# Twelve expert tiles between the last attention groups, and a second table for the other 27

**Trace summary.** One profiled execution on the slowest core, in us unless ns is written; L12 is line 12 of the kernel. 1 busy time (PEld: TensorE's weight loads), 2 busy tenths in 40 slices (PEclk: granted clock), 3 DMA queues, 4 the chain that ended last, 5 costly groups with the idle time before them and its releaser, 6 DMA issues.

```text
span 306.4 us, 6452 instructions
## 1 busy us (share of the span) xinstructions
PE 258.2 (84%) x1845; PEld 219.4 (72%) x1846; DVE 208.6 (68%) x446; ACT 183.6 (60%) x507; POOL 166.9 (54%) x120
## 2 busy tenths in 40 slices
PE   5988879999999999999998987410799999999950
PEld 4533758778787887787886867310699999999950
DVE  1531397897998989979989598180167777777740
ACT  2646266686685866767747241410478888888830
POOL 3003629369098596795985957741035555555550
PEclk9999799999999999999999999755599999999995
DMA  6930010100101103002010020244323343443310
GB/s 181 428 159 19 2 35 0 36 1 2 34 0 38 69 2 122 3 0 72 0 54 17 1 71 17 104 121 104 72 70 97 89 104 102 95 103 103 96 24 0
DMA packets 17285, 20.27 MB, mean 66 GB/s; under 512 B 2982, under 2 KB 14186, under 8 KB 17008
## 3 DMA queue, kind: packets, MB, share of 16 engines
q1 hardware_dynamic: 13680, 12.78, 15.1%
q0 software_dynamic: 2784, 6.33, 6.0%
q10 hardware_dynamic: 800, 0.90, 1.0%
HBM read 12.48 MB, written 7.97 MB: 67 GB/s over the span
## 4 chain that ended last, share of the span: by engine, by line
PE 36%; POOL 31%; issue 20%; DVE 4%; ACT 3%; DMA 2%; POOLq 1%; SPq 0%; ACTq 0%; DVEq 0%
POOL qk L348 13%; PE bank L579 12%; POOL av L365 11%; PE ps_zl L585 8%; POOL expert_rows L374 6%; PE bank L585 4%; PE bank L415 3%; PE bank L406 3%; DMA expert_rows<-rows,pos 2%; PE ps_e L574 2%; POOL qk L356 1%; PE bank L434 1%; PE ps_zl L510 1%; DMA zin<-expert_rows 1%; POOLq L337 1%
## 5 line engine op out<-in xcount | busy, mean ns | idle before, releaser
L348 POOL TENSOR_TENSOR qk<-kext 128x1792 f32<-128x1792 f32 x16 | 55.3, 3455 | 24.6 <-ACT kext L685 24.6
L393 POOL DMA_INDIRECT out_dram<-x2s,oid x39 | 38.3, 983 | 52.6 <-DVE x2s L1065 52.6
L406 PE MATMUL bank<-identg,av 128*128 128x128 f32 x512 | 60.4, 274 | 7.2 <-POOL av L365 4.8
L406 PEld LDWEIGHTS bank<-identg,av 128*128 128x128 f32 x512 | 56.2, 140 | 13.5 <-POOL av L365 6.7
L365 POOL TENSOR_TENSOR av<-e,kext 128x2048 f32<-128x2048 f32 x8 | 34.5, 4308 | 39.8 <-ACT e L709 39.8
L929 DVE TENSOR_TENSOR av<-ps_e,kext 128x2048 f32<-128x2048 f32 x24 | 54.8, 2282 | 0.2 <-ACT ps_e L703 0.2
L579 PE MATMUL bank<-zt,w1t 128*128 128x128 f32 x312 | 43.3, 284 | 0.7 <-ACT zt L790 0.7
L1054 DVE TENSOR_TENSOR av<-bank,b1t 128x512 f32<-128x512 f32 x39 | 27.0, 692 | 21.3 <-PE bank L579 21.3
L579 PEld LDWEIGHTS bank<-zt,w1t 128*128 128x128 f32 x312 | 39.7, 199 | 1.4 <-ACT zt L790 1.4
L374 POOL DMA_INDIRECT expert_rows<-rows,pos x32 | 31.3, 977 | 14.3 <-issue 8.4
L406 PEld LDWEIGHTS bank<-identg,qk 128*128 128x128 f32 x256 | 30.3, 147 | 6.1 <-issue 4.2
(11 more groups left out here) (137 smaller groups left out, 476.9 us busy)
## 6 DMA issues: line engine op xcount, KB each, us to landing
rest<-expert_rows SPq DMA_DIRECT2D x39, 65.0 KB
zin<-expert_rows SPq DMA_DIRECT2D x39, 64.0 KB
w1s<-in_w_dram SPq DMA_DIRECT2D x1, 2048.0 KB, 7.6
w2s<-in_w_dram SPq DMA_DIRECT2D x1, 2048.0 KB, 12.1
x_in<-in_xT_dram SPq DMA_DIRECT2D x7, 256.0 KB, 2.7
expert_rows<-tail SPq DMA_DIRECT2D x5, 129.0 KB, 4.2
out_dram<-x2s,oid POOLq DMA_INDIRECT x39
expert_rows<-tail ACTq DMA_DIRECT2D x4, 129.0 KB, 4.7
```

What stands on the lines that cost most here:

```text
L348: gp.tensor_tensor(dst, q, qo, ALU.mult).then_inc(s_qk_sb, 1)
L393: gp.indirect_dma_start(out_rows, bass.IndirectOffsetOnAxis(ap=oid[u][:, 0:1], axis=0), orow[u], None, bounds_check=T - 1, oob_is_err=Fals ...
L406: return mm(dst, src, ident, is_transpose=True, start=start, stop=stop)
```

**Timings so far.**

| what | value |
|---|---|
| median of 3 runs | 305.06 us (304.83 to 306.33) |
| profiled execution, its own time | 308.15 us |
| its span | 306.4 us |
| TensorE busy | 258.2 us (84%) |
| VectorE busy | 208.6 us (68%) |
| ScalarE busy | 183.6 us (60%) |
| GpSimd busy | 166.9 us (54%) |

**Computes.**

```python
x = x + attn(cond(x, cond_512))                      # modulated map, scan over the tokens
z = cond2(x, cond_512)                               # attention over heads, per token
x_flat = z.reshape(-1, 128)                          # 4096 tokens
probs = softmax(x_flat @ gate_w)
idx, wt = argmax(probs), max(probs)
for e in range(8):
    h = gelu(x_flat @ w1[e] + b1[e])                 # 128 -> 512
    y = h @ w2[e] + b2[e]                            # 512 -> 128
    out += where(idx == e, wt, 0) * y
return x + out
```

**Patch.** After five groups at least 2560 rows are placed, of which at most 8 x 127 lie in tiles that are not full, so at least twelve tiles are full. VectorE lists twelve such tiles from the counts after five groups, and SyncE loads their rows once five groups are scattered. The steps of the first six tiles stand between those of the last groups, those of the next six after them, with the second table (the other 27 tiles) computed between them. All blank rows are written by SyncE between the loads, the PSUM space of the tiles moves to other banks, and ScalarE swaps its activation table to Gelu and back.

```diff
+    EG, EARLY = 5, 12
+    LATE = NS - EARLY
+    assert EG * GT - NE * (P - 1) > (EARLY - 1) * P
...
         def table_entry(kind, i, engine, most):
-            return nc.values_load(tab[0:1, kind, bass.ds(i, 1)], engines=(engine,), min_val=0, max_val=most,
+            entry = tab_e[0:1, kind, i:i + 1] if isinstance(i, int) and i < EARLY else tab_l[0:1, kind, bass.ds(i - EARLY, 1)]
+            return nc.values_load(entry, engines=(engine,), min_val=0, max_val=most,
...
+            sp.wait_ge(s_etab_sb, 1)
+            sp.wait_ge(s_scat, 16 * EG * G)
             r = [first_row(0, u) for u in range(3)]
...
+            load_rest(1, 1, first_row(1, 1))
+            sp.wait_ge(s_tail_row, 1)
+            tails(0)
...
+            load_rest(3, 1, first_row(3, 1))
+            sp.wait_ge(s_tab_sb, 1)
+            sp.wait_ge(s_zero_done, 16)
+            sp.wait_ge(s_tails_done, 16 * NE)
+            sp.wait_ge(s_scat, 16 * B)
+            load_z(4, 0, first_row(4, 0))
...
             for s in range(NG + 5):
                 if 0 <= s - 1 < NG:
                     opposite_products(s - 1)
                     score_products(s - 1, 1)
+                if s - 4 == NG - 1:
+                    send(0, 0, 0)
+                    send(1, 1, 0)
                 if 0 <= s - 4 < NG:
                     scatter(s - 4)
...
                 if 0 <= e < NG:
                     ranks(e)
+                if s == NG + 3:
+                    up(1, 1)
+                if s == NG + 2:
+                    z_transpose(0, 2)
+                    up(0, 1)
                 if 0 <= c < NG:
                     score_sums(c, 1)
                 if 0 <= d < NG:
                     out_product(d)
+                if s == NG + 2:
+                    up(0, 2)
+                    z_transpose(1, 0)
+                    down_next(0, 0)
                 if 0 <= c < NG:
                     score_tokens(c, 1)
+                if s == NG + 1:
+                    pe.wait_ge(s_exp_ld, 48)
+                    pe.wait_ge(s_diag_sb, NG)
+                    pe.wait_ge(s_kext_sb, NG)
+                    z_transpose(0, 0)
...
                 if 0 <= d < NG:
                     gate_and_tokens(d)
+                if s == NG + 1:
+                    pe.wait_ge(s_x2_rows, NG)
+                    up(0, 0)
+                    z_transpose(0, 1)
+                if s == NG + 2:
+                    pe.wait_ge(s_attS_sb, NG)
+                    down_next(0, 1)
+                    up(1, 0)
+                    z_transpose(1, 1)
+                    down_next(0, 2)
...
+            z_transpose(1, 2)
+            down_next(1, 0)
+            up(1, 2)
+            z_transpose(2, 0)
+            down_next(1, 1)
+            for q in range(2, EARLY // 3):
+                tile_steps(q)
             pe.wait_ge(s_tab_sb, 1)
...
                 if 0 <= d < NG:
                     z_out(d)
+                if s == NG + 1:
+                    act.wait_ge(s_etab_sb, 1)
+                    act.wait_ge(s_exp_ld, 48)
+                    weights_in(0, 0)
+                    tokens_in(0, 0)
+                if s == NG + 2:
+                    gelu(0, 1)
+                    z_copy(1, 0)
+                    gelu(0, 2)
...
                 if 0 <= d < NG:
                     z_rows(d)
+                if s == NG + 1:
+                    z_copy(0, 1)
+                    weights_in(0, 2)
+                if s == NG + 2:
+                    weights_in(1, 1)
+                    act.preload_act_table(ACT.Exp)
...
                 if 0 <= d < NG:
                     gate_exp(d)
+                if s >= NG + 1:
+                    act.preload_act_table(ACT.Gelu)
                 if 0 <= c < NG:
                     att_style(c)
+                if s == NG + 1:
+                    gelu(0, 0)
+                    tokens_in(0, 2)
+                if s == NG + 2:
+                    tokens_in(1, 1)
+                    gelu(1, 0)
...
                 if 0 <= e < NG:
                     route_position(e)
+                if s == NG + 2:
+                    bias_up(0, 1)
+                    bias_up(0, 2)
+                    finish(0, 0)
...
                     route_before(d)
+                if s == NG + 2:
+                    finish(0, 1)
+                    bias_up(1, 0)
+                if 0 <= d < NG:
                     route_weight(d)
                     route_reciprocal(d)
                 if a < NG:
                     states(a)
+                if s == NG:
+                    early_table()
+                    early_done()
+                if s == NG + 1:
+                    dve.wait_ge(s_dsum_ps, 2 * NG)
+                    bias_up(0, 0)
                 if 0 <= c < NG:
                     divide(c)
...
+            finish(0, 2)
+            bias_up(1, 1)
+            late_counts()
+            finish(1, 0)
+            bias_up(1, 2)
+            late_left()
+            finish(1, 1)
+            bias_up(2, 0)
+            late_past()
+            finish(1, 2)
+            bias_up(2, 1)
+            late_rows()
+            finish(2, 0)
+            bias_up(2, 2)
+            tile_steps(3)
+            with dve.Fori(EARLY // 3, NS // 3) as q:
                 tile_steps(q)
```

```diff
+            def early_table():
+                dve.wait_ge(s_x2_rows, NG)
+                step(v.tensor_copy(e_more, first_full[:, :, :]))
+                step(tt(e_more, base[:, :].unsqueeze(2).to_broadcast([P, NE, B]), e_more, ALU.is_gt))
+                step(v.reduce_sum(e_full[:, 0, :], e_more, AX))
...
+                v.tensor_copy(tab_e[:, 0, :], e_ex[:, 0, :])
+                v.tensor_copy(tab_e[:, 1, :], e_at[:, 0, :]).then_inc(s_etab_sb, 1)
...
+            def weights_in(q, u):
+                r = expert(q, u)
+                a_(w1t[u][:, :], w1s[:, bass.ds(r, 1), :].rearrange("p a f -> p (a f)"), ACT.Copy)
+                a_(b1t[u][:, :], b1s[:, bass.ds(r, 1), :].rearrange("p a k -> p (a k)"), ACT.Copy)
...
+            def gelu(q, u):
+                r = expert(q, u)
+                act.wait_ge(s_hb_sb, q * 3 + (u + 1))
```

More of the change, by code:

```diff
@@ L53, in adaln_attn_ffn @@
         ps_d = ps_zl[:, 0:512]
-        ps_h, ps_y = bank[0:3], [ps_av[:, 0:P], ps_zl[:, 0:P], ps_zl[:, 512:512 + P]]
-        ps_z = ps_e[:, 0, 0:HALF, :].rearrange("p o h -> p (o h)")
+        ps_e01, ps_e23 = (ps_e[:, 2 * i:2 * i + 2, :, :].rearrange("p k s h -> p (k s h)") for i in range(2))
+        ps_z = ps_b[:, 0:P]
+        ps_h = [ps_a, ps_s, ps_e01]
+        ps_y = [ps_e23[:, 0:P], ps_av[:, 0:P], ps_e23[:, 0:P]]
         zl = ps_zl[:, 0:4 * ZS].rearrange("p (k c) -> p k c", k=G)
@@ L75, in adaln_attn_ffn @@
         iota_k = sb("iota_k", [P, NE, B])
+        first_full = sb("first_full", [P, NE, B])
         iota_i = sb("iota_i", [P, NS, NE])
@@ L140, in adaln_attn_ffn @@
         cum = sb("cum", [P, NE])
[L141 to L144, removed]
+        full = sb("full", [P, NE])
+        prev = sb("prev", [P, NE])
+        e_from = sb("e_from", [P, EARLY])
+        done = sb("done", [P, NE + 1])
+        done_step = sb("done_step", [P, NE])
+        left = sb("left", [P, NE])
+        shift = sb("shift", [P, NE])
+        past = sb("past", [P, LATE, NE])
+        pasts = sb("pasts", [P, LATE, NE])
+        tabf = sb("tabf", [P, 4, LATE])
+        tab_e = sb("tab_e", [P, 2, EARLY], U32)
+        tab_l = sb("tab_l", [P, 2, LATE], U32)
         tail_row = sb("tail_row", [P, NE], U32)
@@ L226, in adaln_attn_ffn @@
         s_scat = sem("scat")
+        s_early = sem("early")
+        s_etab_sb = sem("etab_sb")
         s_tab_sb = sem("tab_sb")
@@ L297, in load_rest, with tails @@
                 sp.dma_start(rest[u][:, :], rows_dram[bass.ds(r, P), CX:RW]).then_inc(rest_ld[u], 16)
+            def tails(first):
+                for ex in range(first, first + NE // 2):
+                    r = tail_of(ex, mybir.EngineType.SP)
+                    sp.dma_start(rows_dram[bass.ds(r, P), :], tail[:, :]).then_inc(s_tails_done, 16)
+            sp.wait_ge(s_etab_sb, 1)
+            sp.wait_ge(s_scat, 16 * EG * G)
             r = [first_row(0, u) for u in range(3)]
@@ L305, in _ @@
             load_z(1, 1, first_row(1, 1))
-            with sp.Fori(1, NS // 3 - 1) as q:
+            load_z(1, 2, first_row(1, 2))
+            load_rest(1, 0, first_row(1, 0))
+            load_z(2, 0, first_row(2, 0))
+            load_rest(1, 1, first_row(1, 1))
+            sp.wait_ge(s_tail_row, 1)
+            tails(0)
+            load_z(2, 1, first_row(2, 1))
+            load_rest(1, 2, first_row(1, 2))
+            load_z(2, 2, first_row(2, 2))
+            load_rest(2, 0, first_row(2, 0))
+            tails(NE // 2)
+            load_z(3, 0, first_row(3, 0))
+            load_rest(2, 1, first_row(2, 1))
+            load_z(3, 1, first_row(3, 1))
+            load_rest(2, 2, first_row(2, 2))
+            load_z(3, 2, first_row(3, 2))
+            load_rest(3, 0, first_row(3, 0))
```

(203 more changed lines are left out.)

18 lines of the change are left out of this document (3 added, 15 removed).

**After the run.** The kernel now needs 2.5% less time.

The changed kernel takes 298.55 us (297.31 to 299.51) against 305.69 us of the kernel before beside it: ratio 0.9754, interval 0.9715 to 0.9793. It is faster by 2.5%, about 7.5 us, where 20 were forecast, and 298.55 us lies outside the stated range. In six of the eight traces of this document, those of these two kernels among them, the first score sums (near 32 us) run at the low clock, 3.53 to 3.60 us for sixteen records where the two others show 1.97, which moves all that follows by some 1.9 us.

The account below looks back on a forecast made before the run. TensorE was taken to bound the expert tiles, at 1.92 us each; 28 us gained less about 8 returned makes 20, and 305 - 20 = 285, taken as 284.5 us, range 277 to 292.

Parts of the forecast that it names:

- 28 us of gain: Most that could come from moving twelve tiles into TensorE's hole ahead of the expert tiles: 23.0 plus about 5 us.
- twelve tiles at 1.92 us: Twelve expert tiles moved into TensorE's idle hole (22.4 of 40.4 us from 175 to 215.4) take 23.0 us off the end.
- 5 for the start of the tile pipeline and the low clock: Hidden first up-product (2.07 us at low clock) and last group's 2.18 us gate product halved: together about 5 us.
- 8 us returned: Loss on the last group's chain, from first early rows, early table and early steps: about 8 us.
- The strongest way to the other side: ScalarE's extra table read and two table swaps: tiles 0.4 us slower (16 us), chain 13 us late, 306 us; slower 0.03.
- 4.5 us for first early rows that TensorE meets too soon: Value sum ready at 180.62 stands behind the transpose of early rows, there near 185.6: delay put at 4.5 us.
- 1.5 for a table on VectorE in a stretch too short for it: Early table, some 17 small VectorE steps, about 4.5 us, starting in an idle stretch of 2.86 us: 1.5 us.
- 2 for early steps ahead of the last group's and for the second table's: Early steps before the last group's gate and ranks, and second table's steps between tiles, add an estimated 2 us.

**Why the prediction was wrong.**

Forecast were 284.5 us and a gain of 20; measured were 298.55 us, ratio 0.9754, a gain of some 7.5. The direction was right, the size was not.

**The main cause: eight blank writes in the queue that loads the rows.** The change lets SyncE alone write the eight blank blocks that close the experts' lists, between the row loads of the tiles, four at a time. In the trace its issues come in the order of the program. The queue sent nothing from 206.9 to 209.9 us, waiting for addresses that need the last group's counts, then spent 3.75 us on issuing four blocks, and only at 214.71 us sent the load of the rows of tile 8 (of 39, counted from 1; tiles 1 to 12 are the early ones), which had nothing to do with either. TensorE waited 4.41 us for them and then worked at the low clock, 2.07 us for eight products instead of 1.06. The transposes of tiles 7 to 11, five tiles that at 1.92 us each are 7.7 us from first to last, were 16.4 us apart. With the blank blocks written long before, at addresses worked out ahead for these inputs, the same five were 9.5 us apart and the kernel took 291.94 us (ratio 0.9592 instead of 0.9754): 5 us by the ratios and 6.2 us in the traces, the largest single part of the 12.5 us by which the gain fell short. That edit removes the wait for the addresses, the issue time and the traffic at once; how the 5 to 6 us divide among the three was not tried. The Trainium skill ("DMA: Bandwidth & Descriptors", "Anatomy of one DMA — SWDGE (gpsimd) path") says that DMA engines do not wait on semaphores, and that any semaphore wait happens on the issuing sequencer before dispatch. SyncE's trace agrees, with 3.0 us in which a load that was free to go stood behind such a wait.

**The step that failed.** The forecast set 28 us of gain (twelve tiles at 1.92 us, 23.0, and 5 for the start of the tile pipeline and the low clock) against 8 us returned. The return is the step that failed: it was looked for on the last group's chain alone. The second six tiles, those after the last group, were taken at 1.92 us each, and SyncE's queue, whose blank writes the diff shows between the loads, stood in no term; it cost 5 to 6 us. The 28 us themselves were set too high as well, as told below. The strongest way to the other side, every tile 0.4 us slower through ScalarE, did not come: from 240 to 270 us the changed kernel's TensorE is busy 30.00 of 30.00 us with 265 records, just as in the kernel before.

**The last group's chain: found where it was sought, and less than was set aside.** The forecast held 8 us back for it: 4.5 us for first early rows that TensorE meets too soon, 1.5 for a table on VectorE in a stretch too short for it, 2 for early steps ahead of the last group's and for the second table's. The last group's row positions came 5.6 us later, at 207.71 instead of 202.14 us. Most of that is the wait for the first early rows: TensorE idled 5.17 us, and ScalarE too stood 4.56 us in front of the copy of the first transpose, with the last group's exps behind it. With the transpose and its copy placed after the last group's value sum and exps, the positions came 3.7 us earlier and the kernel took 293.97 us (ratio 0.9667). So this is a second loss, of 3 to 4 us, and it lies within what was set aside.

**The two together.** With the blank writes early and the first transpose later the kernel took 290.83 us (ratio 0.9527).

**The second table's steps on VectorE: no cause in the changed kernel.** Computed near the kernel's start they left 298.20 us, ratio 0.9728 against 0.9754: VectorE had time to spare, as the late rows held the tiles up (it stood 5.14 us before its step at 220.15 us). With the blank writes and the first rows out of the way as well the kernel took 289.03 us (0.9420), and tiles 7 to 11 were 7.7 us apart; the interval meets that of the kernel without this third edit, so no cost of the table is shown there either.

**The gain itself was set too high.** The 28 us were called the most that could come. In the kernel before, TensorE idled 24.0 us in the whole stretch from 175 us to the middle of its last products, so filling every gap, the start of the tiles included, is worth 24.0; the rest would have to come from the clock. In the changed kernel nothing came from it: the same 784 records were busy 96.9 us, and 96.7 before. The last group's gate product did halve (1.09 us instead of 2.18), but behind the wait for the first rows sixteen products took 3.23 us, where 1.97 is the time at the full clock, and behind the wait of tile 8 eight took 2.07 us instead of 1.06. From 205 to 229 us the mean granted clock was 0.86; with the blank blocks early it was 1.00 there. In the traces of the edits the same records were busy 94.5 us (blank blocks early, 173.09 to 278.87 us) to 95.6 us (blank blocks early and first transpose later, 174.96 to 278.13 us), so the clock gave back 2.2 us at best.

**Why 17 of the 20 do not bear the forecast out.** With the blank writes early, the first transpose later and the second table early, 17 us of the forecast 20 appear (306.04 to 289.03 us on the same chip), and TensorE's stretch still holds 7.2 us of idle time (175.44 to 278.10 us). But without the 4.5 us that it had set aside for the first rows the forecast's own sum would have been 24.5 us or more, so that 17 lies near 20 is luck. The blank addresses and the table's counts in these edits are worked out ahead for these inputs, so the times measure the losses and are not those of a kernel for other inputs.

**What stays open.** Even with all three edits 1.46 us of the idle time that is left stands in front of an up-product whose copy is behind two activation-table loads of ScalarE. In the changed kernel the chain to the blank addresses runs through the same place: table loads to 207.60, copy 207.61, up-product 207.94, VectorE's bias step 209.13, addresses 209.74 us, 2.0 us behind the positions, where the kernel before had 0.1. The loads were not taken out in an experiment. Behind this wait eight products took 1.92 us with the blank writes early and the first transpose later, and 1.91 us with the second table early as well, but 1.06 us behind the same wait in the changed kernel; why the clock fell in some and not in others is open too.

**What to carry to other kernels.**

When work is moved into a hole, price every queue that it passes through, not the engines alone: a write that needs a late result, placed in program order ahead of loads that need nothing, makes the loads late too. Early addresses for the writes took this loss away here; another queue for them, or a place behind the loads that the bottleneck needs next, would be the ways for unknown inputs, and neither was tried. And where early work is woven into a chain that still decides the end, place its first wait after the chain's work that is ready, on each engine that touches it.

**What the runs showed of the hardware that was not expected.**

A row load that reads its own address from the table keeps SyncE's queue busy for about 0.83 us in the changed kernel (loads in a row start at 215.90, 216.74 and 217.57); where a load uses an address already read it follows after 0.52 us (235.19 and 235.71). An early tile needs two of the first kind, 1.66 us of its 1.92, so by this estimate 0.26 us per tile is left, against some 6.6 us for issuing eight blank writes (3.75 and 2.81).

A change of ScalarE's activation table and back cost 1.28 us each way here. ScalarE's timeline of the changed kernel:

```profile
204.78 1.28 ACT L877 ACT_TABLE_LOAD   x1
206.07 0.23 ACT L812 ACTIVATE le<-ld 128x32 f32<-128x32 f32 x1
206.32 1.28 ACT L885 ACT_TABLE_LOAD   x1
207.61 0.28 ACT L824 ACTIVATE zt<-bank 128x128 f32<-128x128 f32 x1
```

The activation behind each load starts 0.01 us after its end, and the second load 0.02 us after the end of the activation before it. The Trainium skill ("ScalarE: Activation LUTs", "What ACT_TABLE_LOAD costs") gives about 1283 ns for the load and about 1380 ns more of drain for every switch to a different set. The load agrees, at 1.28 us; no such drain shows in this trace, where the program places the loads ahead of their functions.
